# Fused four-layer kernel: the shared expert's up weights, the last row scatters and the first tile rows moved to other places of the program

## Chip, cores and metric

One core of one Trainium2 chip runs the whole kernel. The metric is the device time of one execution in microseconds (us), the median of three runs. The profile is of one more execution.

## What is computed

Four pre-norm layers on 2048 tokens of width 256 (8 sequences of 256). Each layer adds an attention and a feed-forward part to the residual `x`. The change touches the end of the last attention and the last feed-forward part, a mixture of 32 experts with a shared expert:

```python
scores = jax.nn.sigmoid(x @ gate_w)              # 2048 x 32
# all but the 2 best of 4 groups are masked out, 6 experts chosen of what is left
weights = weights / jnp.sum(weights, axis=-1, keepdims=True)
...
g = jax.lax.ragged_dot(xs, w_gate, group_sizes)  # rows sorted by expert
u = jax.lax.ragged_dot(xs, w_up, group_sizes)
d = jax.lax.ragged_dot(jax.nn.silu(g) * u, w_down, group_sizes)
...
shared = jax.nn.silu(x @ sw_gate) * (x @ sw_up) @ sw_down
return (expert_out + shared).reshape(B, S, H)
```

The expert hidden width is 176, that of the shared expert 352.

## The kernel before

The kernel is a row of stages. Each stage is one block in which the five engines run programs of their own, tied by semaphores; at its end (L606 for the attention, L2769 for the expert stage) every engine drains and all meet at a barrier, after which semaphores are cleared (L63) and a second barrier follows (L64).

**Last attention (`wide_attention_stage`, L606).** Its last 32 slots are numbered `s` = 0 to 31. Beside the attention they carry the routing of the next stage (`Dispatch`, L2388 on): as each sequence (batch, `b` = 0 to 7) is finished, its tokens are normed, turned on TensorE, multiplied with the router, limited to two groups, six experts chosen, and a place in a DRAM table of rows worked out. Batch `b` has its steps at fixed slots: statistics in slot 4(b+1)+1, norm +2, copy and logits +3, limit +4, choice and ranks +5, places +6. The rows (256 normed values, 32 gates and an id, 1216 bytes) are then scattered into DRAM by GpSimd, 12 indirect DMAs for a batch, three in each of the slots +6 to +9 (`pool_end`, L2519). The semaphores `sent` count them: `sent[0]` batches 0 to 3, `sent[1]` batches 4 and 5, `sent[2]` batch 6, `sent[3]` batch 7. Batch 5 has its scatters in slots 30 to 33, so six of the twelve stand in the attention's last two slots. The loads that the attention needs, and the routing's tables, are issued by SyncE in the norm stage ahead of it (`norm_stage`, L183).

**Expert stage (`routed_stage`, L2671 on).** It goes on with slots 32 to 41 while the shared expert runs. `in_order` (L2688) sets the order on TensorE, ScalarE and VectorE: four chunks `c` of 512 tokens by three pieces `k` of the hidden width, twelve steps `m` = 3c+k. In step `m` TensorE makes gate and up (`shared_up`, L2832), ScalarE the silu into `s_acted` (`shared_activate`, L2902), VectorE the product into `s_hidden` (`shared_gated`, L2964). One step after a chunk, TensorE makes its down product (`shared_down`, L2843) and VectorE adds it to `x` (L2971). Up of step `m` waits for the product of step m-2, since the banks are two.

Between these steps stands the routing. On VectorE the order is: `hook(32)`, product of step 0, `hook(33)`, product of step 1, and so on. `hook(33)` first waits for the four small tables (`steps`, `below`, `numbers`, `iota`) and casts `below` (L2935), then chooses batch 6's experts (L2608 to L2639) and takes batch 7's statistics (L2591, L2595). TensorE's `hook(33)` needs that choice (L2549), GpSimd's slot 33 needs those statistics (L2498, L2501) before its scatters. After batch 7's ranks three small products (`count`, L2811 to L2819) give each of 127 tiles of 128 rows its expert and its place (`expert_ready`).

`s_hidden` and `s_acted` lie in the part of `weights` where the attention kept its rows (`rows_at` on). So VectorE's product of step 3, the first into `s_hidden[1]`, waits for `sent[1]`:

```python
if c == 1 and k == 0:
    dve.wait_ge(dispatch.sent[1], all_sent(1))
```

and the expert weights of those columns come late, in four loads, each behind the semaphore that frees its place: behind `sent[2]`, `sent[3]`, the down products of chunk 2, and those of chunk 3.

**SyncE's order in the expert stage** (L2776 on): `shared` (up and down weights of the shared expert), the four tables, the expert weights' first 34048 columns, the four late loads, then for each tile a register load of its place and the load of its rows (L2791, L2792) into a ring of eight buffers that lie in `norm_ffn`, the normed and turned tokens that `shared_up` reads.

**The tiles.** `steps_of` (L2704) runs them in a pipeline of four: transpose (L2855), up (L2866), transpose of the hidden (L2874), down (L2883); GpSimd adds each product to one of two sums in DRAM (L3017). The first transpose waits for the rows and for all five weight loads.

Of the kernel before, what the change touches and what calls it, by code (L numbers as in the profile page):

```python
# [25 lines left out]
I32 = mybir.dt.int32  # L26
# [4 lines left out]
P = 128  # L31
B, S, C = 8, 256, 256
TILES = B * S // P
KT = C // P
# [310 lines left out]
def wide_attention_stage(core, cfg, w_in, consts_in, measured=False, dispatch=None):  # L345
# [15 lines left out]
    with Stage(core) as st:  # L361
# [236 lines left out]
        if dispatch:  # L598
# [5 lines left out]
                   + ([(staged_last, w_in[G - 1], last_w_loaded)] + dispatch.early_loads if dispatch else []), measured=measured, normed=normed)  # L604

        with nc.Block() as block:  # L606

            @block.sync
            def _(sp):
                def load_z(u):  # L610
                    need(sp, piece_done, (u.n - 1) * NP)
                    for part, source in enumerate((core.norm_t_high, core.norm_t_low)):
                        sp.dma_start(z[u.parity][part][:].bitcast(F32), source[:, :, bass.ds(u.b * S, S)].bitcast(F32))\
                            .then_inc(z_loaded[u.parity], 16)

# [26 lines left out]

                over_units(sp, work)
# [328 lines left out]
            def _(pool):  # L972
# [21 lines left out]
                def late_begin(s):  # L994
                    if s == HG:
# [5 lines left out]
                           end=lambda s: dispatch.pool_end(pool, s))  # L1001
# [1349 lines left out]
class RoutedExperts:  # L2351
# [3 lines left out]
    def __init__(self, experts, top, hidden, gated, act, groups, tiles, shared, sums):  # L2355
        self.E, self.top, self.H, self.gated, self.act = experts, top, hidden, gated, act
        self.groups, self.tiles, self.shared, self.sums = groups, tiles, shared, sums
        self.width = KT * hidden * (2 if gated else 1) + -(-hidden // P) * C
        self.row = -(-(C + experts + 1) // 16) * 16
        self.id_at, self.gates_at = self.row - 1, C  # L2360
        self.room = TILES * P
        assert self.row == BLANK
# [25 lines left out]
class Dispatch:  # L2388
# [13 lines left out]
    SENT = (4, 6, 7, 8)  # L2402

    def __init__(self, core, cfg, scratch, stack, rows_stack, router_in, earlier_in, base_in, token_in):
# [39 lines left out]
        self.count = 0  # L2444
        self.early_loads = [(self.router_w[:], router_in, self.loaded), (self.base[:], base_in, self.loaded),
                            (self.token[:], token_in, self.loaded), (self.earlier[:], earlier_in, self.loaded)]

# [220 lines left out]
def routed_stage(core, cfg, dispatch, rows_stack, weights_in, shared_in, tables_in, out):  # L2668
# [3 lines left out]
    RING, OUT_RING = 8, 6  # L2672
    x_bank, up_bank, h_bank, y_bank = bank[0:2], bank[2:4], bank[4:6], bank[6:8]
# [6 lines left out]
    shared_down_at = SB * 2 * KT * P  # L2680
    shared_width = shared_down_at + SB * C
# [42 lines left out]
    with Stage(core) as st:  # L2724
        rows_stack.close()
        weights = st.stack.enter_context(nc.sbuf_tensor(core.unique("weights"), [P, E * W], F32, side="right"))
        shared = st.sb("shared", [P, shared_width])
# [4 lines left out]
        again = Arena(shared, 0)  # L2732
        x_t = [again.take(P, [KT, P]) for _ in range(2)]
        acted = [again.take(P, [H]) for _ in range(2)]
        hidden = [again.take(P, [KL * P]) for _ in range(2)]
        hidden_t = [again.take(P, [KL, P]) for _ in range(2)]
        assert again.at <= shared_width
# [9 lines left out]
        iota, expert_of = st.sb("iota", [P, E]), st.sb("expert_of", [P, NT])  # L2747
        place = st.sb("place", [1, NT])
        expert_at, place_at = st.sb("expert_at", [1, NT], I32), st.sb("place_at", [1, NT], I32)
# [3 lines left out]
        shared_loaded, tables_loaded, weights_loaded = st.sem("shared_loaded"), st.sem("tables_loaded"), st.sem("weights_loaded")  # L2753
# [15 lines left out]
        with nc.Block() as block:  # L2769

            @block.sync
            def _(sp):
# [3 lines left out]
                sp.dma_start(shared[:], shared_in).then_inc(shared_loaded, 16)  # L2776
                for target, source in TABLES:
                    sp.dma_start(target[:], source).then_inc(tables_loaded, 16)
                load_weights(0, rows_at)
                for n in (2, 3):  # L2780
                    sp.wait_ge(dispatch.sent[n], all_sent(n))
                    load_weights(batch_rows(Dispatch.SENT[n - 1]), batch_rows(Dispatch.SENT[n]))
                sp.wait_ge(s_y_done, 2 * (CHUNKS - 1))
                load_weights(rows_at, rows_at + SB * CHUNK)
                sp.wait_ge(s_y_done, 2 * CHUNKS)
                load_weights(rows_at + SB * CHUNK, batch_rows(Dispatch.SENT[1]))
                sp.wait_ge(expert_ready, 1)
                for e in range(NT):
                    if e >= RING:
                        sp.wait_ge(added[(e - RING) % SUMS], landed(e - RING))  # L2790
                    at = sp.value_load(place_at[0:1, e:e + 1], min_val=0, max_val=E * cfg.room)  # L2791
                    sp.dma_start(tile_rows[e % RING], scratch.rows[bass.ds(at, P), :]).then_inc(row_loaded[e % RING], 16)  # L2792
# [13 lines left out]
            def _(pe):  # L2806
# [14 lines left out]
                def shared_up(c, k):  # L2821
                    m = c * SB + k
                    if m == 0:
                        pe.wait_ge(shared_loaded, 16)
                    if k == 0:
                        pe.wait_ge(dispatch.copied, (c + 1) * PER_CHUNK)
                    need(pe, s_hidden_ready, m - 1)
                    tokens = slice(c * CHUNK, (c + 1) * CHUNK)
                    for u, (to, done) in enumerate(((s_gate_bank, s_gate_done), (s_up_bank, s_up_done))):
                        for kt in range(KT):  # L2830
                            at = ((k * 2 + u) * KT + kt) * P
                            ins = nc.tensor.matmul(to[m % 2][:], shared[:, at:at + P], dispatch.norm_kt[:, kt, tokens],  # L2832
                                                   start=(kt == 0), stop=(kt == KT - 1))
                        ins.then_inc(done, 1)

                def shared_down(c):
                    pe.wait_ge(s_hidden_ready, (c + 1) * SB)
                    for j in range(TC // 2):
                        need(pe, shared_added, 2 * (c - 1) + j + 1)
                        for t in (2 * j, 2 * j + 1):  # L2840
                            for k in range(SB):
                                at = shared_down_at + k * C
                                ins = nc.tensor.matmul(y_bank[j][:, (t % 2) * C:(t % 2 + 1) * C], s_hidden[c % 2][:, k, t * P:(t + 1) * P],  # L2843
                                                       shared[:, at:at + C], start=(k == 0), stop=(k == SB - 1))
# [16 lines left out]
                def up(e):  # L2861
                    expert[e] = pe.value_load(expert_at[0:1, e:e + 1], min_val=0, max_val=(E - 1) * W)
# [59 lines left out]
            def _(dve):  # L2922
# [15 lines left out]
                def count(n):  # L2938
# [9 lines left out]
                    else:  # L2948
                        dve.wait_ge(numbers_done, 1)
                        nc.vector.tensor_scalar(expert_of[:], number_bank[:, 0:NT], float(E - 1), None, ALU.min)  # L2950
                        nc.vector.tensor_scalar(expert_at[:], number_bank[0:1, 0:NT], float(E - 1), float(W), ALU.min, ALU.mult)
                        after(nc.vector.tensor_tensor(place[:], numbers[0:1, :], number_bank[0:1, NT:2 * NT], ALU.subtract))
                        after(nc.vector.tensor_scalar(place[:], place[:], float(P), None, ALU.mult))
                        after(nc.vector.scalar_tensor_tensor(place[:], number_bank[0:1, 0:NT], float(cfg.room), place[:], ALU.mult, ALU.add))
                        nc.vector.tensor_scalar(place_at[:], place[:], float(E * cfg.room), None, ALU.min).then_inc(expert_ready, 1)
# [382 lines left out]
def four_layers_kernel(nc, d, out):  # L3338
# [8 lines left out]
    with ExitStack() as stack:  # L3347
# [17 lines left out]
        with ExitStack() as right:  # L3365
            rows_stack = ExitStack()
            dispatch = Dispatch(core, routed, routed_scratch, right, rows_stack, d["router_3"], d["earlier"], d["base_3"], d["token_3"])
# [191 lines left out]
```

## Time and profile before

| | us |
|---|---|
| runs | 3006.2, 2997.63, 3010.77 |
| median | 3006.2 |
| profiled execution | 3010.14 |
| its span, first to last instruction | 3008.3 |
| last attention's end to the first expert tile | 2571 to 2662 |
| 127 expert tiles | 2662 to 2980 |
| mean granted TensorE clock | 0.915 of full speed |

Over the whole span TensorE is busy 2607.2 us (87%), VectorE 1955.4 (65%), ScalarE 1547.4 (51%), GpSimd 915.0 (30%). A share over the span says little of the 91 us between the attention and the tiles, where the change lies. Times in the rows are us from the span's start. A row of the timeline has start, length, engine, line, operation, what it writes and reads, and in brackets the idle time before it with what ended it. PEld is TensorE's weight load, and a q behind an engine's name is its sequencer or, for SP, its DMA issues. "To landing" counts from a DMA's issue to its semaphore.

### The profile page before, as it was taken

To read this page: it belongs to the slowest core of one execution; us is meant where nothing else is said; L and a number is where in the kernel's file an instruction comes from. 1 tells how busy PE (TensorE), PEld (TensorE's weight loads), DVE (VectorE), ACT (ScalarE), POOL (GpSimd) and SP (SyncE) were. 2 spreads that over 40 slices of the span, in tenths; PEclk is the share of its full clock that TensorE was granted. 3 is DMA by queue.
4 is the path that set the end of the run, shared out by engine and by line. 5 is a ranking of instruction groups with operands and counts; after the bars stand their busy time and mean duration, and the time that the engine had idled before them with its cause. 6 is when DMAs were issued, how large, how long until landed. Compare 5 with 4: busy or idle time off the path is not lost. (4 is left out here: it accounts for less than half of the span.)

```text
span 3008.3 us, 64777 instructions
## 1 busy us (share of the span) xinstructions
PE 2607.2 (87%) x19821; PEld 2195.1 (73%) x19821; DVE 1955.4 (65%) x6103; ACT 1547.4 (51%) x4636; POOL 915.0 (30%) x820
## 2 busy tenths in 40 slices
PE   6984986699996699999967589999999989799996
PEld 5762554566664599999955489999999988467774
DVE  5667323688785688878863567777777788445554
ACT  5885221699995555555562344444554444223332
POOL 2110786201101422222226511111111144536664
PEclk8996755799998799999989799999999999899998
DMA  6003455899401111110114433233323234756777
GB/s 195 2 2 126 90 93 126 291 362 340 170 2 46 63 36 54 36 53 28 36 75 143 177 98 100 86 104 103 102 84 102 82 125 139 320 113 115 116 116 158
DMA packets 241445, 346.39 MB, mean 115 GB/s; under 512 B 30593, under 2 KB 208313, under 8 KB 238113
## 3 DMA queue, kind: packets, MB, share of 16 engines
q1 hardware_dynamic: 202208, 282.08, 29.0%
q0 software_dynamic: 38976, 61.11, 11.0%
q8 instruction: 131, 2.15, 0.3%
q14 instruction: 130, 1.06, 0.1%
HBM read 108.56 MB, written 150.64 MB: 86 GB/s over the span
## 5 line engine op out<-in xcount | busy, mean ns | idle before, releaser
L666 PE MATMUL bank<-norm_t_high,w 128*128 128x256 f32 (+1 forms) x2176 | 446.7, 287 | 8.3 <-DVE w L865 8.3
L830 ACT ACTIVATE probs<-bank,neg_max 128x256 f32<-128x256 f32 (+1 forms) x512 | 224.4, 443 | 407.9 <-DVE inv L946 398.6
L666 PEld LDWEIGHTS bank<-norm_t_high,w 128*128 128x128 f32 x2176 | 363.6, 194 | 9.0 <-issue 9.0
L1269 ACT ACTIVATE probs<-neg_scores,bound 128x256 f32<-128x256 f32 (+1 forms) x768 | 367.0, 486 | 3.8 <-DVE bound L1340 3.2
L666 PE MATMUL bank<-norm_t_low,w 128*128 128x256 f32 (+1 forms) x1088 | 310.2, 285 | 0.0
L1340 DVE CUSTOM_DVE_ANT_0 neg_scores<-bank,table 128x256 f32<-128x256 f32 (+1 forms) x768 | 261.7, 397 | 64.1 <-PE bank L1181 64.1
L981 POOL TENSOR_TENSOR summed<-turned 128x512 f32<-128x512 f32 x64 | 82.5, 1288 | 614.7 <-DVE turned L897 604.9
L726 PE MATMUL bank<-k,q 128*128 128x256 f32 (+1 forms) x1536 | 245.4, 296 | 0.0
L3017 POOL DMA_INDIRECT sums<-norm_ffn x127 | 197.3, 1553 | 156.7 <-ACT norm_ffn L2914 142.1
L952 DVE SCALAR_TENSOR_TENSOR x_sb<-bank,inv,x_sb 128x256 f32<-128x256 f32 (+1 forms) x512 | 224.3, 480 | 29.8 <-DVE inv L946 19.5
L838 ACT ACTIVATE probs_t<-bank 128x384 fp32r<-128x384 f32 (+1 forms) x256 | 139.5, 545 | 199.7 <-PE bank L736 199.5
L666 PE MATMUL bank<-w,out_t 128*128 128x256 f32 x1536 | 229.6, 285 | 11.3 <-DVE out_t L938 11.1
L753 PE MATMUL bank<-probs_t,v 128*128 128x256 f32 (+1 forms) x1536 | 218.2, 278 | 1.4 <-DVE probs_t L933 1.2
L666 PEld LDWEIGHTS bank<-w,out_t 128*128 128x128 f32 x1536 | 201.7, 190 | 15.3 <-DVE out_t L938 11.6
L666 PEld LDWEIGHTS bank<-norm_t_low,w 128*128 128x128 f32 x1088 | 211.4, 194 | 0.0
L1193 PE MATMUL bank<-ident_sb,probs 128*128 128x128 f32 x1408 | 194.7, 280 | 12.2 <-ACT probs_t L1276 11.9
L726 PEld LDWEIGHTS bank<-k,q 128*128 128x128 f32 x1536 | 197.2, 192 | 10.2 <-issue 0.2
L753 PEld LDWEIGHTS bank<-probs_t,v 128*128 128x128 f32 x1536 | 199.3, 190 | 3.4 <-DVE probs_t L933 2.9
L1193 PEld LDWEIGHTS bank<-ident_sb,probs 128*128 128x128 f32 x1408 | 157.0, 143 | 57.4 <-issue 30.4
L1377 POOL TENSOR_SCALAR k_placed<-k_t,place 128x512 f32<-128x512 f32 x48 | 74.3, 1563 | 391.4 <-ACT k_t L1243 391.4
L1348 DVE COPY probs_t<-bank 128x512 f32<-128x512 f32 (+1 forms) x192 | 123.6, 644 | 82.1 <-PE bank L1193 81.5
L2866 PE MATMUL bank<-weights,shared 128*128 x508 | 173.4, 464 | 1.6 <-issue 1.2
(439 smaller groups left out, 6037.7 us busy)
## 6 DMA issues: line engine op xcount, KB each, us to landing
rows<-blank SPq DMA_DIRECT2D x1, 77976.0 KB, 241.1
z<-norm_t_high SPq DMA_DIRECT2D x96, 256.0 KB, 2.5
z<-norm_t_low SPq DMA_DIRECT2D x96, 256.0 KB, 2.5
norm_ffn<-rows SPq DMA_DIRECT2D x127, 152.0 KB, 2.6
weights<-in_experts SPq DMA_DIRECT2D x1, 17024.0 KB, 49.3
q_turned<-halves SPq DMA_DIRECT2D x256, 64.0 KB, 2.0
k_turned<-halves SPq DMA_DIRECT2D x256, 64.0 KB, 2.0
rows<-in_attention SPq DMA_DIRECT2D x7, 1280.0 KB, 6.4
```

The source lines that it names most:

```text
L666: ins = nc.tensor.matmul(out, stationary(a), moving(c), start=(kt == 0 and m == 0), stop=(kt == n - 1 and m == 2))
L726: ins = nc.tensor.matmul(s[:, score_columns(causal, t)], qq[a][:, j, t * P:(t + 1) * P], kk[c][:, kj, 0:width], start=False, stop=(n == 2 ...
L753: ins = nc.tensor.matmul(o_bank[:, to], vv[a][:, kt, jv * P:(jv + 1) * P], pp[c][:, of], start=(kt == 0 and n == 0), stop=(kt == QT - 1 an ...
L830: ins = nc.scalar.activation(probs[j % 2][:, t, 0:width], s_bank[j % 2][:, score_columns(causal, t)], ACT.Exp, bias=neg_max[j % 2][:, t:t ...
L838: nc.scalar.activation(probs_t[j % 2][0][:], t_bank[:, 0:NB], ACT.Copy).then_inc(t_high, 1)
L952: ins = nc.vector.scalar_tensor_tensor(tile, y_bank[j % 2][:, t * C:(t + 1) * C], inv[j % 2][:, t:t + 1], tile, ALU.mult, ALU.add)
L1193: ins = nc.tensor.transpose(t_bank[g % 2][:, at:at + P], probs[q % 2][g][:, t, kt * P:(kt + 1) * P], core.ident[:])
L1269: ins = nc.scalar.activation(probs[q % 2][g][:, t, 0:width], neg_scores[g][:, t, 0:width], ACT.Exp, bias=bound[q % 2][:, g, t:t + 1], scal ...
L1340: ins = nc.vector.tensor_tensor_reduce(out=neg_scores[g][:, t, 0:width], in0=s_bank[g][:, t * S:t * S + width], in1=table[:, at:at + width ...
L1348: nc.vector.tensor_copy(probs_t[q % 2][g][:], t_bank[1][:, 0:NB]).then_inc(t_by_dve, 1)
L2866: ins = nc.tensor.matmul(up_bank[e % 2][:, 0:COLUMNS], x_t[e % 2][:, kt, :], weights[:, kt * COLUMNS:][:, bass.ds(expert[e], COLUMNS)], st ...
L3017: nc.gpsimd.indirect_dma_start(scratch.results[e % SUMS], bass.IndirectOffsetOnAxis(ids, 0), product[e % OUT_RING], None, compute_op=ALU.a ...
```

## The change

Five edits:

1. The shared expert's weights are split. The up part (`shared_up`, 128 x 1536, 768 KB) has a buffer of its own from the attention on and is loaded at the end of the norm stage's loads ahead of the last attention. The down part (`shared_down`, 128 x 768, 384 KB) is loaded first in the expert stage.
2. In the expert stage the big load of expert weights stands ahead of the four tables.
3. The scatters of slots 30 and 31 (`HELD = 2`) are issued by GpSimd at the start of the expert stage, ahead of those of slot 32.
4. SyncE loads the rows of the first five tiles before the last weight load, once the ups of chunks 0 to 2 are done. They lie in columns that chunk 3 does not read.
5. TensorE waits for the weights in the first tile's up and no longer in its first transpose. The second transpose stands ahead of that too.

```diff
@@ wide_attention_stage
-                   + ([(staged_last, w_in[G - 1], last_w_loaded)] + dispatch.early_loads if dispatch else []), measured=measured, normed=normed)
+                   + ([(staged_last, w_in[G - 1], last_w_loaded)] + dispatch.early_loads + dispatch.late_loads if dispatch else []), measured=measured, normed=normed)
...
-                           end=lambda s: dispatch.pool_end(pool, s))
+                           end=lambda s: dispatch.pool_end(pool, s) if s < dispatch.SLOTS * B - dispatch.HELD else None)
@@ Dispatch
+        self.shared = sb("shared_up", [P, cfg.shared_ups])
+        self.late_loads = [(self.shared[:], shared_in[:, 0:cfg.shared_ups], self.shared_loaded)]
@@ routed_stage
+    EARLY_ROWS = (TILES * P - 512) // ROW
-        shared = st.sb("shared", [P, shared_width])
+        downs = st.sb("shared_down", [P, cfg.shared_downs])
...
-                sp.dma_start(shared[:], shared_in).then_inc(shared_loaded, 16)
+                sp.dma_start(downs[:], shared_in[:, cfg.shared_ups:]).then_inc(downs_loaded, 16)
+                load_weights(0, rows_at)
                 for target, source in TABLES:
                     sp.dma_start(target[:], source).then_inc(tables_loaded, 16)
-                load_weights(0, rows_at)
...
                 load_weights(rows_at, rows_at + SB * CHUNK)
+                sp.wait_ge(expert_ready, 1)
+                sp.wait_ge(s_up_done, (CHUNKS - 1) * SB)
+                for e in range(EARLY_ROWS):
+                    load_rows(e)
                 sp.wait_ge(s_y_done, 2 * CHUNKS)
                 load_weights(rows_at + SB * CHUNK, batch_rows(Dispatch.SENT[1]))
-                sp.wait_ge(expert_ready, 1)
-                for e in range(NT):
+                for e in range(EARLY_ROWS, NT):
...
 def transpose_rows(e):
-                    if e == 0:
-                        pe.wait_ge(expert_ready, 1)
-                        pe.wait_ge(zeroed, 1)
-                        pe.wait_ge(weights_loaded, 16 * WEIGHT_LOADS)
...
 def up(e):
+                    if e == 0:
+                        pe.wait_ge(expert_ready, 1)
+                        pe.wait_ge(zeroed, 1)
+                        pe.wait_ge(weights_loaded, 16 * WEIGHT_LOADS)
...
-                for s in range(FIRST, LAST + 4):
-                    dispatch.pool_begin(pool, s)
+                for s in range(FIRST - Dispatch.HELD, LAST + 4):
+                    if s >= FIRST:
+                        dispatch.pool_begin(pool, s)
                     dispatch.pool_end(pool, s)
```

Two places show how instructions move. The first is SyncE at the start of the expert stage (`shared` and `shared_down` are the shared expert's weights, `in_experts` the experts', `place_at` the tiles' places). Before:

```order
L2776 DMA shared<-in_shared 128x2304
L2778 DMA steps<-in_steps 32x16
L2778 DMA below<-in_below 32x32
L2778 DMA numbers<-in_numbers 32x127
L2778 DMA iota<-in_experts_iota 128x32
L2774 DMA weights<-in_experts 128x4x8512
L2774 DMA weights<-in_experts 128x608 x2
L2774 DMA weights<-in_experts 128x1536
L2774 DMA weights<-in_experts 128x2112
L2791 TENSOR_LOAD place_at
```

The same place in the changed kernel:

```order
L2781 DMA shared_down<-in_shared 128x768
L2779 DMA weights<-in_experts 128x4x8512
L2784 DMA steps<-in_steps 32x16
L2784 DMA below<-in_below 32x32
L2784 DMA numbers<-in_numbers 32x127
L2784 DMA iota<-in_experts_iota 128x32
L2779 DMA weights<-in_experts 128x608 x2
L2779 DMA weights<-in_experts 128x1536
L2789 TENSOR_LOAD place_at
```

The load of 128x4x8512 stood behind the tables and now stands ahead of them, and five tiles' rows stand ahead of the load of 128x2112. The second place is GpSimd at the boundary between the two stages (the branch at L606 is the attention's end). Before:

```order
L2498 TENSOR_SCALAR var_eps<-meanvar 128x2
L2501 TENSOR_TENSOR rstd<-var_eps,minus_half 128x2
L2519 DMA rows<-rows,slot 65664x304 x9
L606 UNCONDITIONAL_BRANCH
L63 ISA
L3008 UNCONDITIONAL_BRANCH
L2519 DMA rows<-rows,slot 65664x304 x3
L2498 TENSOR_SCALAR var_eps<-meanvar 128x2
L2501 TENSOR_TENSOR rstd<-var_eps,minus_half 128x2
L2519 DMA rows<-rows,slot 65664x304 x27
```

The same place in the changed kernel:

```order
L2503 TENSOR_SCALAR var_eps<-meanvar 128x2
L2506 TENSOR_TENSOR rstd<-var_eps,minus_half 128x2
L2524 DMA rows<-rows,slot 65664x304 x3
L606 UNCONDITIONAL_BRANCH
L63 ISA
L3021 UNCONDITIONAL_BRANCH
L2524 DMA rows<-rows,slot 65664x304 x9
L2503 TENSOR_SCALAR var_eps<-meanvar 128x2
L2506 TENSOR_TENSOR rstd<-var_eps,minus_half 128x2
L2524 DMA rows<-rows,slot 65664x304 x27
```

Six scatters have crossed the boundary: nine stand ahead of slot 33's first instruction where three stood.

## Rows read from the trace of the kernel before

**Rows 1.** Stretches (us, busy time and count by engine, granted clock, DMA share, GB/s).

```profile
2571.00:2582.00 11.00, 0.00 (x0) 0.00 (x0) 2.27 (x14) 1.54 (x2) 2.87 (x3) 0.58 0.47 166
2582.00:2591.00 9.00, 8.96 (x16) 3.85 (x17) 2.80 (x15) 1.19 (x2) 0.00 (x0) 0.76 0.97 413
2700.00:2980.00 280.00, 278.71 (x1337) 207.73 (x1336) 140.28 (x554) 88.03 (x223) 172.46 (x112) 1.00 0.70 114
```

**Rows 2.** Chain that ended last, 2576 to 2662: start, length, what.

```profile
2576.47 5.52 DMA shared<-in_shared
...
2582.04 5.87 PE bank L2832 x8
...
2588.03 0.69 DVE weights L2964
2588.72 0.08 DVE below_bf L2935
...
2595.31 14.33 DMA rows<-rows,slot
...
2616.48 0.20 PE bank L2549
...
2656.57 3.87 DMA norm_ffn<-rows
...
2661.93 2.71 PE bank L2866 x4
```

**Rows 3.** Drains at L606, the attention's end (ns min/median/max, start).

```profile
L606 POOLq DRAIN  x1: 12969/12969/12969, 2562.6 to 2562.6; - x1
...
L606 DVEq DRAIN  x1: 859/859/859, 2570.6 to 2570.6; - x1
```

**Rows 4.** Timeline of GpSimd: third and last scatter of the last nine.

```profile
2561.05 0.96 POOL L2519 DMA_INDIRECT rows<-rows,slot  x1 [0.30 <-issue]
...
2569.17 0.96 POOL L2519 DMA_INDIRECT rows<-rows,slot  x1 [0.30 <-issue]
```

**Rows 5.** DMA issues of SyncE: count, KB each, median us to landing.

```profile
rows<-blank SPq DMA_DIRECT2D x1, 77976.0 KB, 241.1
...
weights<-in_experts SPq DMA_DIRECT2D x1, 17024.0 KB, 49.3
...
steps<-in_steps SPq DMA_DIRECT2D x1, 2.0 KB, 5.0
```

**Rows 6.** Line L2384, the two writes issued behind rows<-blank (2176 KB each).

```profile
L2384 SPq DMA_DIRECT2D sums<-blank x2: 7083/120346/233609, 547.7 to 781.3; - x2
...
DMA to landing us min/median/max: 18.4/132.3/246.2
```

**Rows 7.** Timeline of SyncE: rows<-blank, then two issues of the expert stage.

```profile
546.81 0.80 SPq L2380 DMA_DIRECT2D rows<-blank  x1
...
2576.47 0.35 SPq L2776 DMA_DIRECT2D shared<-in_shared  x1
2576.87 0.42 SPq L2778 DMA_DIRECT2D steps<-in_steps  x1
```

**Rows 8.** DMA queues, 2582 to 2609: packets, MB, share of 16 engines.

```profile
q1 hardware_dynamic: 349, 10.80, 92.9%
q0 software_dynamic: 235, 0.78, 7.1%
```

**Rows 9.** Timeline of TensorE, 2582 to 2605.

```profile
2582.04 9.29 PE L2832 MATMUL bank<-norm_ffn,shared 128*128 128x512 f32 x16 [11.62 <-DMA shared<-in_shared]
2591.16 0.19 PE L2549 MATMUL bank<-chosen_bf,earlier_bf 128*128 128x64 bf16 x1
...
2604.68 3.60 PE L2832 MATMUL bank<-norm_ffn,shared 128*128 128x512 f32 x8
```

**Rows 10.** Weight loads (L2774) of 2655 to 2656, the last of five.

```profile
L2774 SPq DMA_DIRECT2D weights<-in_experts x1: 327/327/327, 2655.2 to 2655.2; - x1
...
DMA to landing us min/median/max: 4.8/4.8/4.8
```

**Rows 11.** Timeline of SyncE, norm stage ahead of the last attention, first z.

```profile
1718.32 0.33 SPq L183 DMA_DIRECT2D tables<-in_rotation  x1
...
1721.39 0.43 SPq L183 DMA_DIRECT2D earlier<-in_earlier  x1
1731.16 0.66 SPq L613 DMA_DIRECT2D z<-norm_t_high  x1
```

More of the change, by code:

```diff
@@ L2360, in __init__ @@
         self.id_at, self.gates_at = self.row - 1, C
-        self.room = TILES * P
+        self.room, self.shared_ups, self.shared_downs = TILES * P, -(-shared // P) * 2 * KT * P, -(-shared // P) * C
         assert self.row == BLANK
@@ L2402, with __init__ @@
     SENT = (4, 6, 7, 8)
-    def __init__(self, core, cfg, scratch, stack, rows_stack, router_in, earlier_in, base_in, token_in):
+    HELD = 2
+    def __init__(self, core, cfg, scratch, stack, rows_stack, router_in, earlier_in, base_in, token_in, shared_in):
         nc = core.nc
@@ L2731, in routed_stage @@
         assert free.at <= KT * TILES * P
-        again = Arena(shared, 0)
+        again = Arena(dispatch.shared, 0)
         x_t = [again.take(P, [KT, P]) for _ in range(2)]
+        hidden = [again.take(P, [KL * P]) for _ in range(2)]
         acted = [again.take(P, [H]) for _ in range(2)]
-        hidden = [again.take(P, [KL * P]) for _ in range(2)]
+        assert again.at <= cfg.shared_ups
+        again = Arena(downs, 0)
         hidden_t = [again.take(P, [KL, P]) for _ in range(2)]
-        assert again.at <= shared_width
+        assert again.at <= cfg.shared_downs
         room = Arena(weights, rows_at)
@@ L2746, in routed_stage @@
         over, tiles_of, past = st.sb("over", [E, TILES]), st.sb("tiles_of", [E, 1]), st.sb("past", [E, 1])
-        iota, expert_of = st.sb("iota", [P, E]), st.sb("expert_of", [P, NT])
-        place = st.sb("place", [1, NT])
-        expert_at, place_at = st.sb("expert_at", [1, NT], I32), st.sb("place_at", [1, NT], I32)
+        iota, expert_of, place = st.sb("iota", [P, E]), st.sb("expert_of", [P, NT])[:], st.sb("place", [1, NT])[:]
+        expert_at, place_at = st.sb("expert_at", [1, NT], I32)[:], st.sb("place_at", [1, NT], I32)[:]
         picked = st.sb("picked", [P, E])
         gate = st.sb("gate", [P, RING])
-        shared_loaded, tables_loaded, weights_loaded = st.sem("shared_loaded"), st.sem("tables_loaded"), st.sem("weights_loaded")
+        tables_loaded, weights_loaded, downs_loaded = st.sem("tables_loaded"), st.sem("weights_loaded"), st.sem("downs_loaded")
         chain, ready, counts_done, tiles_ready, past_done = st.sem("chain"), st.sem("ready"), st.sem("counts_done"), st.sem("tiles_ready"), st.sem("past_done")
@@ L2831, in shared_up @@
                             at = ((k * 2 + u) * KT + kt) * P
-                            ins = nc.tensor.matmul(to[m % 2][:], shared[:, at:at + P], dispatch.norm_kt[:, kt, tokens],
+                            ins = nc.tensor.matmul(to[m % 2][:], dispatch.shared[:, at:at + P], dispatch.norm_kt[:, kt, tokens],
                                                    start=(kt == 0), stop=(kt == KT - 1))
@@ L2837, in shared_down @@
                     pe.wait_ge(s_hidden_ready, (c + 1) * SB)
+                    if c == 0:
+                        pe.wait_ge(downs_loaded, 16)
                     for j in range(TC // 2):
@@ L2841, in shared_down @@
                             for k in range(SB):
-                                at = shared_down_at + k * C
+                                at = k * C
                                 ins = nc.tensor.matmul(y_bank[j][:, (t % 2) * C:(t % 2 + 1) * C], s_hidden[c % 2][:, k, t * P:(t + 1) * P],
-                                                       shared[:, at:at + C], start=(k == 0), stop=(k == SB - 1))
+                                                       downs[:, at:at + C], start=(k == 0), stop=(k == SB - 1))
                         ins.then_inc(s_y_done, 1)
                 def transpose_rows(e):
-                    if e == 0:
-                        pe.wait_ge(expert_ready, 1)
-                        pe.wait_ge(zeroed, 1)
-                        pe.wait_ge(weights_loaded, 16 * WEIGHT_LOADS)
                     pe.wait_ge(row_loaded[e % RING], 16 * (e // RING + 1))
@@ L2949, in count @@
                         dve.wait_ge(numbers_done, 1)
[L2950 to L2955, printed above, removed]
+                        nc.vector.tensor_scalar(expert_of, number_bank[:, 0:NT], float(E - 1), None, ALU.min)
+                        nc.vector.tensor_scalar(expert_at, number_bank[0:1, 0:NT], float(E - 1), float(W), ALU.min, ALU.mult)
+                        after(nc.vector.tensor_tensor(place, numbers[0:1, :], number_bank[0:1, NT:2 * NT], ALU.subtract))
+                        after(nc.vector.tensor_scalar(place, place, float(P), None, ALU.mult))
+                        after(nc.vector.scalar_tensor_tensor(place, number_bank[0:1, 0:NT], float(cfg.room), place, ALU.mult, ALU.add))
+                        nc.vector.tensor_scalar(place_at, place, float(E * cfg.room), None, ALU.min).then_inc(expert_ready, 1)
                 def shared_gated(c, k):
@@ L3366, in four_layers_kernel @@
             rows_stack = ExitStack()
-            dispatch = Dispatch(core, routed, routed_scratch, right, rows_stack, d["router_3"], d["earlier"], d["base_3"], d["token_3"])
+            dispatch = Dispatch(core, routed, routed_scratch, right, rows_stack, d["router_3"], d["earlier"], d["base_3"], d["token_3"],
+                                d["shared_3"])
             wide_attention_stage(core, wide[3], d["attention_3"], [d["rotation"]], measured=True, dispatch=dispatch)
```

11 lines of the change are left out of this document (6 added, 5 removed).

## Prediction

> **What bounds the kernel now.** I read the stretches first, to see which part of the span the change can touch. The tiles run with TensorE busy 278.71 of 280 us [rows 1]; nothing in the change makes a tile's work shorter. Ahead of them are 91 us in which the engines wait for each other and for DMA, and there every edit lies. So I read the chain that ended last through that stretch, then the drains at the boundary, then the DMA queues.
>
> The chain [rows 2] shows four things. It begins with the load of `shared`, 5.52 us in which TensorE has nothing. Then comes the first up, a product on VectorE, and `below_bf`, which starts at 2588.72 directly behind that product: the tables had long landed. From 2595.31 it waits 14.33 us for the last scatter of batch 5, and goes on with batch 7's ranks on TensorE at 2616.48. It ends in a load of rows, 3.87 us, and the first tile's up at 2661.93. Ahead of 2576 stand the drains [rows 3]: VectorE's ends at 2570.6 + 0.86 = 2571.5, GpSimd's at 2562.6 + 12.97 = 2575.6. The barrier waits for GpSimd alone, 4.1 us.
>
> **Part by part.** The sum is made against the profiled execution, 3010.14 us (span 3008.3), which is 3.9 us above the median of 3006.2; I put the sum on the median at the end.
>
> *Six scatters past the boundary.* GpSimd's last scatter is issued by 2569.17 + 0.96 = 2570.13 and its drain ends 5.5 us later [rows 3, 4]. Without the last six, the last is done issuing at 2562.01 [rows 4]; with the same 5.5 us the drain ends at 2567.5, ahead of VectorE's 2571.5. The barrier then waits for VectorE: **-4.1 us**. Bounds: 0, if the drain is long for another reason, and -4.1, since VectorE is next. SyncE's first issue moves from 2576.47 to 2572.4. What the six cost in the new stage comes below.
>
> *Up weights early.* The 768 KB join the end of seven loads issued from 1718.32 to 1721.39; the next issue on that queue is at 1731.16 [rows 11]. At the rate of the expert load, 17024 KB in 49.3 us [rows 5], 768 KB take 2.2 us, and the gap of 9.8 us covers them and what is before them: 0. If that cover were gone, the first load of `z` would be up to 2.2 us late. TensorE no longer waits 5.5 us at the start of the expert stage. That would be a gain of 5.5 us, if nothing behind it waited for something else. Something does.
>
> *Tables behind the big load.* This is the largest term. `hook(33)` on VectorE waits for all four tables. They now stand on SyncE's queue behind 17024 KB. Does a DMA wait for one issued ahead of it on that queue? The trace has the case: a write of 77976 KB issued at 546.81 lands after 241.1 us, at 787.9 [rows 5, 7]. A write of 2176 KB issued at 547.7 lands after 246.2 us, at 793.9, though its twin, issued at 781.3, needed 18.4 [rows 5, 6]. So it waited for the whole of the large one. The tables themselves agree: 2 KB took 5.0 us behind the 1152 KB of `shared` [rows 5], from 2576.87 [rows 7] to 2581.9, when `shared` landed too.
>
> When does the big load end? Before, SyncE's issues from 2576.47 on, 1152 + 38 + 17024 = 18214 KB, had all landed at 2578.78 + 49.3 = 2628.1, after 51.6 us. Now 384 + 17024 + 38 = 17446 KB: 51.6 x 17446 / 18214 = 49.4 us, from 2572.4: **the tables land at 2621.8**. `below_bf` had its turn at 2588.72, so VectorE stands still until 33.1 us later than before, and that holds the gain of the barrier already. TensorE's ranks of batch 6 and GpSimd's last three scatters of batch 5 both need what VectorE does behind the wait, so all three stop. Bounds: the two queues moved (10.80 + 0.78) MB in 27 us, 429 GB/s with the engines 100% busy [rows 8]; the 17.9 MB at that rate take 42 us and 2 us to start, landing at 2616.4 (+27.7); above, the full 51.6 us, 2624.0 (+35.3). I take 33.1, from the load itself.
>
> The Trainium skill (DMA: Bandwidth & Descriptors, section Specifications) gives a fabric ceiling of 435 GB/s. By that the load would take an estimated 41 us and the stall would end near 2615; the trace shows no such rate for a whole load (17024 KB in 49.3 us, 354 GB/s), and the measurement decides.
>
> *From the wait to the end of the shared expert.* The scatter wait of 14.33 us goes. The reason it was long is the same load: between 2582 and 2609 the scatters' queue moved 0.78 MB, five scatters of 128 x 1216 bytes, beside 10.80 MB [rows 8], that is 5.4 us for each. Now the three last scatters of batch 5 are issued when the load is over. Counted from `below_bf`, the third is issued at +6.6 (2595.31 - 2588.72), and should land some 4 us later. The nine ahead of it need 9 x 5.4 = 49 us beside the load, which lasts 49: they are gone too. What bounds then is TensorE. Before, batch 7's ranks came 27.8 us behind `below_bf` [rows 2]. Its work in between: ranks of batch 6 at +2.4 [rows 9], from there 13.5 us to step 4's up at 2604.68 [rows 9], and steps 4 and 5 at 3.6 us each, 23.1 us in all. But TensorE has then been idle for some 35 us. After its idle 11.62 us the clock of the next stretch was granted at 0.76, between its levels of 1.2 and 2.4 GHz [rows 1], and the first eight products took 5.87 us where the next eight took 9.29 - 5.87 = 3.42 [rows 2, 9]: +2.4. So 25.6 instead of 27.8: **-2.2 us**. Bounds: -4.7 with no loss of clock, +2.5 if it stays low for twice that work or the backlog of scatters holds on.
>
> *First tile.* Five tiles' rows are fetched while chunk 3 runs, and the first transposes come straight behind the last down product. The up then waits for the last weight load, 2655.2 + 4.8 = 2660.0 [rows 10], where it now starts at 2661.93 [rows 2]: **-1.9 us**. Bounds: 0, and -1.9, since that load has to land. The fetches are behind two waits on SyncE, with only the last weight load behind them, and have some 10 us to be issued: 0.
>
> Sum: 33.1 - 2.2 - 1.9 = +29.0 us, or 3039 us for the profiled execution and **3035 us** on the median of 3006.2.
>
> **Rivals.**
>
> *A: small loads pass the large one, but the scatters don't.* The Trainium skill (DMA: Bandwidth & Descriptors, section Queues, rings and completion order) states that completion is not FIFO per issuing engine; by this rule the tables need not wait. As a mechanism of this kernel: they land in about 5 us [rows 5], VectorE goes on at once, and the next wait is for `sent[1]`. Twelve scatters of batch 5 now stand beside the load instead of six. At 5.4 us each [rows 8] nine are through when the load ends at 2621.8, and the rest by about 2624, where before the wait ended at 2609.64: +14, with the first tile's -1.9 +12: 3018 us. Against it speak the 246.2 us of a small write behind a large one [rows 6]. The same section says that each engine consumes its ring in order, which is what those rows show.
>
> *B: faster.* As A, but the scatters' landing is a delay and not a rate, 14.3 us behind the last issue however many there are. The stage starts 4.1 us earlier, step 0's up 9.6 us earlier (2582.04 against 2572.4); GpSimd issues nine scatters from 2573.0, one each 0.96 + 0.30 us [rows 4], until 2584.4, the third after them is issued near 2588.0 and lands at 2602.3, 7.3 us before 2609.64; with -1.9 it is -9.2: 2997 us. It decides if tables issued behind the large load land within 15 us. Rows 8 speak against its second half, rows 6 against its first.
>
> *C: the same stall, but longer.* The wait is there, and beside it the load runs slower or the clock stays low: 35.3 + 2.5 = +37.8, 3044 us.
>
> **How the numbers follow.** My forecast with its bounds, 27.7 - 4.7 - 1.9 = +21 to 35.3 + 2.5 = +38, has 0.89, C as its upper end within it; A 0.06; B 0.04; 0.01 is left for a change that does nothing measurable. A measurement of this kernel can tell about 0.5%, 15 us, from no change: slower begins at 3021. Slower 0.88, since a hundredth of the forecast's case may fall short of it; A and the rest within 0.5%, 0.07; faster 0.05. The runs before spread over 13 us, so I add 5 us at either end: 3006.2 + 21 - 5 = 3022 to 3006.2 + 38 + 5 = 3049. A and B lie outside with 0.1.
>
> **What the profile would show.** Right: GpSimd's drain at L606 ends ahead of VectorE's and the stage starts about 4 us earlier; TensorE runs steps 0 and 1 at once and then has nothing for some 35 us; VectorE's cast of `below` waits for the DMA of the tables, which take about 49 us to land; batch 6's ranks come near 2624; no wait of VectorE for scatters of over 3 us; the first tile's up starts about 5 us behind the last down product and near 2691. Wrong: the tables land within 10 us, or the chain holds a scatter in place of the tables; the drain still ends 5 us behind VectorE's, which would take the barrier's term away.

## The result, and the profile after

The changed kernel takes 3033.12 us (median of six runs, 3024.36 to 3038.18); the kernel before, run beside it, 3004.46 us (six runs, 2997.63 to 3010.77). The ratio is 1.0094 [1.0073, 1.0114]: slower by 28 us, against a forecast of +29.0 and 3035 us. The profiled execution took 3033.7 us, its span 3031.9.

The stretches of after, with the columns of [rows 1]:

```profile
2571.00:2582.00 11.00, 2.57 (x6) 0.78 (x5) 0.00 (x0) 0.60 (x1) 4.12 (x5) 0.84 0.97 412
2584.00:2620.00 36.00, 3.96 (x7) 1.78 (x8) 4.95 (x28) 1.28 (x3) 2.39 (x4) 0.51 0.78 334
2620.00:2630.00 10.00, 10.00 (x43) 6.81 (x42) 2.44 (x6) 2.89 (x4) 7.56 (x9) 1.00 0.31 120
2700.00:2980.00 280.00, 278.59 (x1335) 207.33 (x1334) 140.77 (x557) 87.90 (x222) 172.50 (x112) 1.00 0.69 115
```

The tiles run as before, busy 278.59 of 280 us. New is a hole from 2574 to 2614 in which TensorE, ScalarE and VectorE do nothing and GpSimd only issues the last two of its nine scatters, by 2576.3. In the 36 us from 2584 TensorE is busy 3.96 us and VectorE 4.95, all of it at the end.

The chain that ended last shows what the hole waits for; it answers to [rows 2]:

```profile
2568.27 45.87 DMA iota<-in_experts_iota
2614.16 0.17 DVE below_bf L2948
...
2616.05 0.23 PE bank L2554
2616.33 5.16 PE bank L2843 x8
...
2671.31 5.46 PE bank L2856 x24
2676.79 4.76 DMA weights<-in_experts
2681.54 0.93 issue
2682.48 2.71 PE bank L2879 x4
```

`iota`, 16 KB, needs 45.87 us from its issue, and no scatter stands in the chain any more. The waits of 2560 to 2700 (us in total, times, longest) say who stood still:

```profile
DVE below_bf L2948 <- DMA iota<-in_experts_iota: 43.2, 1, 43.2
PE bank L2554 <- DVE seen L2644: 42.5, 1, 42.5
POOL var_eps L2503 <- DVE meanvar L2600: 40.7, 1, 40.7
```

One wait of VectorE at `hook(33)` holds TensorE (batch 6's ranks) and GpSimd (batch 7's statistics) for as long. SyncE's timeline shows why the tables are late, as [rows 7] for before:

```profile
2564.57 0.36 SPq L2781 DMA_DIRECT2D shared_down<-in_shared  x1
2564.98 1.53 SPq L2779 DMA_DIRECT2D weights<-in_experts  x1
2566.56 0.53 SPq L2784 DMA_DIRECT2D steps<-in_steps  x1
...
2568.27 0.53 SPq L2784 DMA_DIRECT2D iota<-in_experts_iota  x1
```

All were issued within 3.7 us, the big load ahead of the tables. And the drains at L606, as [rows 3]:

```profile
L606 POOLq DRAIN  x1: 9517/9517/9517, 2548.2 to 2548.2; - x1
...
L606 DVEq DRAIN  x1: 859/859/859, 2562.9 to 2562.9; - x1
```

GpSimd's ends at 2557.7, ahead of VectorE's at 2563.8, where before it ended 4.1 us behind.

### The profile page after: what moved, and what is told of

It reads as the page before. It is cut to its first block and busy times, and to the rows that moved or that the text cites. A ratio compares the mean times of both kernels' runs of the same rounds, so it can differ in the third digit from the quotient of the medians.

```text
span 3031.9 us, 64778 instructions
## 1 busy us (share of the span) xinstructions
PE 2602.4 (86%) x19820; PEld 2189.6 (72%) x19821; DVE 1955.5 (64%) x6103; ACT 1548.5 (51%) x4636; POOL 916.4 (30%) x820
## 3 DMA queue, kind: packets, MB, share of 16 engines
q1 hardware_dynamic: 202352, 282.08, 28.7%
## 5 line engine op out<-in xcount | busy, mean ns | idle before, releaser
L2879 PE MATMUL bank<-weights,shared_up 128*128 x508 | 174.9, 467 | 6.9 <-DMA weights<-in_experts 5.3
```

The costliest lines, as they stand in the source:

```text
L2879: ins = nc.tensor.matmul(up_bank[e % 2][:, 0:COLUMNS], x_t[e % 2][:, kt, :], weights[:, kt * COLUMNS:][:, bass.ds(expert[e], COLUMNS)], st ...
```

## The experiments

Ratios are against the kernel before, run beside each version on the same chip, with a 95% interval; us in brackets are the ratio's distance from 1 times some 3004. "Stage" is the time from the end of VectorE's drain to the first tile's up: 90.5 us before (2571.46 to 2661.93), 118.7 after (2563.76 to 2682.48). It comes from one profiled execution of each version and differs from what the ratio gives by up to 4 us.

**The tables ahead of the big load again, all else as in the change.**

```diff
-                load_weights(0, rows_at)
                 for target, source in TABLES:
                     sp.dma_start(target[:], source).then_inc(tables_loaded, 16)
+                load_weights(0, rows_at)
```

> The change with the four tables back ahead of the big weight load; all else as changed. Theory (queue order holds the tables, and scatters get through at 5.4 us each beside the load): the wait of below_bf for the tables is gone, and VectorE's product of step 3 waits for twelve scatters of batch 5 until about the load's end, 50 us into the stage; +12 us on the kernel before (ratio 1.004), some 17 us less than the change. Rival 1 (the tables would be late in either order, since the load fills the engines): below_bf still waits some 40 us, ratio 1.009 as the change. Rival 2 (a scatter's landing is a delay behind its issue, not a rate): scatter wait under 10 us, 9 us faster than the kernel before, ratio 0.997.

Measured: 1.0038 [1.0025, 1.0052] (+11), as expected; stage 102.7 us. So 17 of the 28 us come from the tables' place. The rest is a scatter wait, which the tables' wait had covered (waits, then the chain):

```profile
DVE weights L2977 <- DMA rows<-rows,slot: 34.7, 1, 34.7
```
```profile
2578.74 34.76 DMA rows<-rows,slot
```

**The tables behind the big load, alone, in the kernel before.**

```diff
                 sp.dma_start(shared[:], shared_in).then_inc(shared_loaded, 16)
+                load_weights(0, rows_at)
                 for target, source in TABLES:
                     sp.dma_start(target[:], source).then_inc(tables_loaded, 16)
-                load_weights(0, rows_at)
```

> The kernel before with one edit: the tables behind the big weight load. Theory: below_bf waits for the load's end, 51.6 us behind SyncE's first issue instead of 12.2 us, so +39 us there, less 2 for the scatter wait that goes: +37 us, ratio 1.012. Rival 1 (the loss of the change comes from the held scatters or from the split of the shared weights, the tables are free): ratio 1.000, below_bf not late.

Measured: 1.0095 [1.0077, 1.0112] (+29), stage 122.6 us. This edit alone gives the whole loss; with it in place, the other four together add nothing that the ratios separate. Its chain:

```profile
2567.62 45.23 DMA iota<-in_experts_iota
```

The landing at 2612.85 is 47.8 us behind SyncE's first issue (2565.01). I had expected +37 (ratio 1.012), which lies outside the interval; the stage grew by 32.1 us. Of the 5 us between, 3.8 are the load: I had taken 51.6 us as before. It had 18214 KB as before, but only three scatters beside it (0.47 MB in place of 2.38), since GpSimd's others wait behind VectorE too. Some 1.6 us more were saved between `below_bf` and the last down product (57.4 us, before 61.0, where I had taken off 2).

**Two slots' scatters held over the boundary, alone, in the kernel before.**

```diff
+    HELD = 2
...
-                           end=lambda s: dispatch.pool_end(pool, s))
+                           end=lambda s: dispatch.pool_end(pool, s) if s < dispatch.SLOTS * B - dispatch.HELD else None)
...
-                for s in range(FIRST, LAST + 4):
-                    dispatch.pool_begin(pool, s)
+                for s in range(FIRST - Dispatch.HELD, LAST + 4):
+                    if s >= FIRST:
+                        dispatch.pool_begin(pool, s)
```

> The kernel before with one edit: the scatters of slots 30 and 31 issued in the expert stage. Theory: the barrier ends 4 us earlier, but twelve scatters instead of six now stand beside the load at 5.4 us each, so the product of step 3 waits until about 50 us into the stage: +16 us at that wait, ratio 1.005. Rival 2 (landing is a delay): the barrier's 4 us stay a gain and the scatter wait does not grow, ratio 0.998 to 0.999.

Measured: 1.0035 [1.0020, 1.0050] (+11), stage 104.2 us. The wait for the scatters, in the waits:

```profile
DVE weights L2965 <- DMA rows<-rows,slot: 31.3, 1, 31.3
```

It ends 51.0 us after SyncE's first issue; in the first experiment 50.4, before 33.2. I had expected it 16 us later than before, counted from VectorE's drain; it was 13.7. With twelve scatters of batch 5 beside the load instead of six, the wait lasts until the load is nearly through: here the load landed at 2614.8 (2565.67 + 49.1), the last scatter at 2614.15. So this run alone can't tell a rate of scatters from a wait for the load's end. The changed kernel's nine can: all had landed by 2605.8, 8.3 us ahead of the tables behind the load. The landing is a matter of how many scatters there are.

**Tables first and no scatters held**: what is left is the early up weights and the early rows.

```diff
# against the first experiment
-    HELD = 2
+    HELD = 0
```

> The change with the tables ahead of the load and no scatters held (HELD = 0): what is left is the up weights loaded early and the first rows fetched early. Theory (scatters are a rate beside the load): six scatters from 0.7 us into the stage at 5.4 us each end 33 us in, as before, though step 0's up starts 5.5 us earlier; only the first tile's 1.9 us is gained, ratio 0.9994. Rival 2 (landing is a delay of 14 us behind the last issue, which is 5.5 us earlier): -5.5 - 1.9 = -7.4 us, ratio 0.9975.

Measured: 0.9974 [0.9962, 0.9986] (-8), stage 84.5 us. Faster than I had expected (0.9994): I had counted six scatters at 5.4 us each from the stage's start, 33 us. The wait ended 28.05 us after SyncE's first issue (chain):

```profile
2584.99 14.96 DMA rows<-rows,slot
```

The wait from the third scatter's issue is 14.96 us where it was 14.33 [rows 2]. In both kernels batch 5's last three scatters find the queue empty: the three ahead of them, issued in the expert stage, had landed by 2590.9 before (last issue 2579.7, at most 11.2 us) and by 2581.5 here. So what they need counts from their own issue: 8.8, 11.5 and 14.3 us before, 9.3, 12.0 and 15.0 here, which makes them land some 4.1 us apart. That issue is earlier because step 0's up no longer waits 5.5 us for its weights. Against the first experiment, holding the six costs 19 us by the ratios.

**The tables on ScalarE's queue, big load first, scatters held.**

```diff
# against the change
-                for target, source in TABLES:
-                    sp.dma_start(target[:], source).then_inc(tables_loaded, 16)
...
+                for target, source in TABLES:
+                    act.dma_start(target[:], source).then_inc(tables_loaded, 16)
                 in_order(hook, shared_activate, lambda c: None, lambda n: None)
```

> The change with the four tables issued by ScalarE, on its own DMA queue, at the time the big load runs on SyncE's queue; nothing else moved. Theory (it is the place in SyncE's queue that holds the tables): some 14 small descriptors for each DMA engine, each behind one piece of the load (0.7 us), so the tables land about 10 us into the stage and the kernel goes as with the tables first: held scatters bound it, ratio 1.004. Rival 1 (the load fills the engines, so that nothing small gets through in any queue): below_bf waits some 45 us, ratio 1.009.

Measured: 1.0039 [1.0023, 1.0056] (+12), as with the tables first; stage 101.3 us. The waits and the DMA queues of 2563 to 2592 (packets, MB, share; q1 is SyncE's, q0 GpSimd's, q10 ScalarE's):

```profile
DVE below_bf L2948 <- DMA iota<-in_experts_iota: 18.7, 1, 18.7
...
DVE weights L2977 <- DMA rows<-rows,slot: 15.7, 1, 15.7
```
```profile
q1 hardware_dynamic: 432, 10.20, 84.0%
q0 software_dynamic: 243, 0.79, 6.7%
q10 hardware_dynamic: 288, 0.04, 0.8%
```

The tables land at 2589.8, 25 us after SyncE's first issue and not 49.6: it was mostly their place on SyncE's queue that held them. But they did not come in the 10 us that I had expected: 288 small packets, 18 for each of 16 engines, took 25 us, some 1.4 us each. I had 14 of them at 0.7 us, a figure that no row shows. From 2565 to 2589.8 SyncE's queue moved 9.55 MB, of which some 9.2 are the big load's, about 270 pieces of 34 KB: nearly one piece for each small packet. It cost nothing here, since the scatter wait behind it became shorter by the same.

**The big load behind `sent[1]`.**

```diff
# against the first experiment
+                sp.wait_ge(dispatch.sent[1], all_sent(1))
                 load_weights(0, rows_at)
```

> The change with the tables first and the big load issued only when batch 5's scatters have landed (SyncE waits for sent[1]). Theory: with nothing beside them the twelve scatters land 20 us into the stage, TensorE bounds the shared expert and ends it some 68 us in; but the load ends 70 us in and the scatters of batches 6 and 7 stand beside it, so the last two places of weights come near 80 us: first tile up 82 us in, where before it was 85.5, and the stage starts 4 us earlier: -7 us, ratio 0.9975. Rival 2 (scatters do not compete with the load): the scatter wait would not shrink and the load alone be late, ratio above 1.000.

Measured: 0.9987 [0.9977, 0.9996] (-4), stage 88.0 us. VectorE waits for a scatter no more: `sent[1]` was complete when the load was issued at 2583.58, 18.3 us after SyncE's first issue, with all twelve scatters behind the boundary. Without the load beside them they are a small cost. But it is 3 us less than I had expected (-7, ratio 0.9975). The load ends at 2633.6, and the scatters of batches 6 and 7 now stand beside it. The last of them (chain):

```profile
2613.76 25.63 DMA rows<-rows,slot
```

It lands at 2639.39. SyncE waits for it before it issues the late weights, then the five early rows, and only at 2646.17 the last weights, though the shared expert's last down product had ended at 2635.0. The first tile's up waits 6.62 us for them.

**A quarter of the load first (4256 KB), the rest behind `sent[1]`.**

```diff
# against the first experiment
-        WEIGHT_LOADS = 5
+        WEIGHT_LOADS = 6
...
-                load_weights(0, rows_at)
+                load_weights(0, rows_at // 4)
+                sp.wait_ge(dispatch.sent[1], all_sent(1))
+                load_weights(rows_at // 4, rows_at)
```

> As the run before it, but a quarter of the big load is issued at once and the other three behind sent[1]. Theory: the quarter ends 12 us in, the last three scatters of batch 5 are issued at about 16 us and land within 5 us, the rest of the load takes 36 to 45 us and ends near 60, batches 6 and 7 have their scatters through by some 66: first tile up about 75 us into a stage that starts 4 us earlier, -14 us, ratio 0.995. Rival 2: no better than 0.9975.

Measured: 0.9961 [0.9946, 0.9976] (-12, expected -14), stage 80.0 us. VectorE's scatter wait is 4.9 us. What is late next, in SyncE's timeline and TensorE's:

```profile
2629.43 4.80 SPq L2792 DMA_DIRECT2D norm_ffn<-rows  x5
2634.27 0.43 SPq L2779 DMA_DIRECT2D weights<-in_experts  x1
```
```profile
2641.42 2.71 PE L2881 MATMUL bank<-weights,shared_up 128*128 x4 [7.77 <-DMA weights<-in_experts]
```

The shared expert's last down product ended at 2632.07, and the last weight load, free to go from then on, stood behind the issues of five early rows until 2634.27: 2.2 us of delay that the change had put on SyncE's way. The first up comes 9.35 us behind that product's end, before 6.78.

**No early rows**, twice: with tables first and none held, and with the quarter first.

```diff
-    EARLY_ROWS = (TILES * P - 512) // ROW
+    EARLY_ROWS = 0
```

> Tables first, no scatters held, and no rows fetched early (EARLY_ROWS = 0): against the kernel before only the early up weights are left. Theory: the early rows are worth 1 us (in the changed kernel the first up came 11.2 us behind the start of the last down product, before 12.2), so this is 1 us slower than the run with them and ratio 0.9978; a rival that gives the early rows the whole gain of that run expects 1.000.

> The quarter-first kernel with no rows fetched early. There the last weight load was issued 2.2 us behind the last down product's end, because SyncE was still issuing the five early rows, and the first tile's up came 9.4 us behind that end. Theory: without them the load is issued at once and the first up comes 6.8 us behind, as in the kernel before: 2.5 us less, ratio 0.9953 to the kernel before. A rival that gives the early rows a gain of their own expects 1 to 2 us more, 0.9968.

Measured: 0.9974 [0.9964, 0.9985], stage 86.7 us, the same ratio as with early rows; the first tile's edit is worth nothing that the ratio shows. The traces have 1 us for it: from the last down's start to the first up 12.27 us without, 11.32 with the early rows. With the quarter first, 0.9948 [0.9935, 0.9960], 2987.37 us (median of six runs), stage 77.4 us, the last weights issued 0.1 us behind the last down product's end instead of 2.2. That is the shortest of all versions, 16 us below the kernel before run beside it and, by the two ratios, some 44 below the changed one. Its interval meets that of the quarter with early rows (0.9946 to 0.9976), so this last step is a direction that the trace explains, not one that the ratios separate. In TensorE's timeline its first up comes 6.80 us behind the last down product's end (2628.64), as I had expected and as in the kernel before (6.78):

```profile
2623.18 5.45 PE L2858 MATMUL bank<-shared_down,weights 128*128 128x256 f32 x24 [0.84 <-DVE weights L2979]
...
2635.44 2.71 PE L2881 MATMUL bank<-weights,shared_up 128*128 x4 [0.27 <-DVE shared_up L2991]
```

## Why the prediction was right, by its own steps

The terms are measured from VectorE's drain end, 2571.46 before and 2563.76 after. The first two rows are contained in the third.

| step | forecast | measured |
|---|---|---|
| barrier | -4.1 | -4.2 |
| big load and tables, from SyncE's first issue | 49.4 | 49.6 |
| `below_bf` later, the barrier's gain in it | +33.1 | +33.1 |
| `below_bf` to batch 7's ranks | -2.2 | -3.8 |
| batch 7's ranks to the last down product | 0 | 0.0 |
| first tile | -1.9 | -1.1 |
| sum | +29.0 | +28.2 |

**Barrier: right.** From VectorE's drain end to SyncE's first issue it is now 0.8 us (2563.76 to 2564.57), before 5.0 (2571.46 to 2576.47). GpSimd's drain ends 4.9 us behind its last scatter (2551.81 + 0.96), before 5.5; either way VectorE is the last.

**Tables: right in size and cause.** 2614.14 - 2564.57 = 49.57 us. That it came within 0.2 us of the forecast is in part luck: the term was scaled by SyncE's bytes alone, and the same reckoning was 3.8 us too long for the tables moved alone, where fewer scatters stood beside the load. The write that waited 246.2 us behind a large one [rows 6] carried this term, and the same happened to 2 to 16 KB. The experiment on ScalarE's queue shows that it is the queue and not only the engines' load, which the two writes alone could not tell apart. The Trainium skill (DMA: Bandwidth & Descriptors, section Queues, rings and completion order) has completion not FIFO per issuing engine; nothing of that is seen for these loads. Its other sentence, that each engine consumes its ring in order, agrees: 49.6 us on SyncE's queue, 25 on another. The 429 GB/s bound did not come. It was the rate of both queues, put on the load alone: the 17446 KB came at 360 GB/s, both queues together at 390.

**The wait to batch 7's ranks: right in sign, 1.6 us short.** They come 24.0 us behind `below_bf` (2638.14 - 2614.16), forecast 25.6, before 27.8. TensorE's timeline, as [rows 9]:

```profile
2616.14 5.35 PE L2843 MATMUL bank<-norm_ffn,shared_up 128*128 128x512 f32 x8
...
2631.28 7.03 PE L2843 MATMUL bank<-norm_ffn,shared_up 128*128 128x512 f32 x16
2638.14 0.19 PE L2554 MATMUL bank<-chosen_bf,earlier_bf 128*128 128x64 bf16 x1
```

The clock was mis-sized a little: granted at 0.51 from 2584 to 2620, about its level of 1.2 GHz, it is 1.00 in the stretch from 2620. The first eight products take 5.16 us in the chain, 1.7 more than the 3.44 of the next eight, for which I had 2.4. The other 0.9 us: batch 6's ranks begin 1.9 us behind `below_bf` and not 2.4, and the steps stand closer. TensorE was idle for 42.5 us and not for "some 35": steps 0 and 1 came sooner, which the prediction's own start at 2572.4 gives. The sum did not need that figure. The nine scatters were through before the load ended, as the step assumed: the slowest landed 30.4 us after its issue, by 2605.8 at the latest.

**First tile: mechanism right, 0.8 us short, and the gain not kept in this execution.** The weights landed 10.2 us behind the last down product's start, and the first up starts 0.93 us behind the landing, which the step had at 0: from the last down's start it is 11.17 us, before 12.24. Then the second tile's up takes 2.53 us,

```profile
2685.40 2.53 PE L2879 MATMUL bank<-weights,shared_up 128*128 x4
```

where it took 1.38 before, because the clock of 2685 to 2688 was granted at 0.54 (0.85 in 2664 to 2667 before). The first tile's down product comes 18.30 us behind the last shared down's start, before 18.27. It need not be so: with the tables first and none held the second up took 1.35 us at a granted 0.97, and that down product came at 17.34, against 18.29 without early rows. So there 1 us was kept. The two ratios of 0.9974 can't show it, with intervals of over 3 us to either side. In the sum, the 0.8 us missing here and the 1.6 us gained over the forecast above half cancel.

**The up weights: no cost, as said.** The first load of `z` is issued 9.8 us behind that of `earlier` in both kernels (1721.39 to 1731.16 before, 1717.13 to 1726.91 after). Their gain was hidden by the tables' wait in the changed kernel. The two versions with the tables first and none held show it: step 0's up starts 5.3 us earlier after VectorE's drain, and the scatter wait ends 3.8 to 5.1 us earlier.

**The rivals.** A (+12, 3018 us) is what the kernel does as soon as the tables don't wait: +11 with the tables first, +12 on ScalarE's queue. Its 5.4 us for a scatter were too many, twelve took 2563.76 to 2613.50, 4.1 each; its end is right since twelve took about as long as the load. B's second half, a landing that is a delay however many scatters there are, falls for twelve (34.7 and 31.3 us). Its 14.3 us hold for the three that find the queue empty (14.33 and 14.96), though even these land one by one, 4.1 us apart. I had read [rows 8] as a rate that runs without a break from the stage's start; in the fourth experiment that made my expectation too high by some 5 us. C did not come: the load ran no slower.

One thing the sum can't hold: the profiled spans differ by 23.6 us, not 28.2. The stages ahead ended 7.7 us earlier in after's execution than in before's. That is no gain of the change: with only the tables moved they ended 11.5 us earlier (2559.96), though the code ahead of the stage was that of before. The tiles took 3.0 us longer (349.4 and 346.4 us from the first up to the end): -7.7 + 28.2 + 3.0 = 23.5. The medians of six runs, 28.7 us apart, lie close to the stage's 28.2.

## What to carry to other kernels

Before a large load is put ahead of small ones on a queue, look for who waits for the small ones: here 38 KB behind 17 MB stopped three engines for 41 to 43 us, and putting the small ones ahead of it again gave back 17 us. A transfer taken off one wait (the drain, 4 us) and put beside a large load can cost four times that, and the worst wait hides the next one; so undo edits one at a time and in pairs, since here one edit alone gave +29 and another alone +11, and both with all the others +28. The better way was to cut the large load in two, with the urgent scatters in between.

## What the runs showed that I had not expected

- A load's time depends on the scatters beside it, not on its bytes alone: the same 18214 KB took 47.8 us beside 0.47 MB of scatters and 51.6 beside 2.38 MB. Both queues together moved 399 and 408 GB/s; 390 in the changed kernel (49.6 us).
- Small packets on a third queue beside a large load and scatters: some 1.4 us for each, nearly one piece of the load between two of them, 25 us for four tables of 38 KB.
- With the queues otherwise quiet, twelve scatters were landed within 18.3 us of SyncE's first issue; beside the load they took 50.
- The first tile's up starts 0.93 us after its weights' landing (0.91 to 0.94 in the other versions where it waits for them), with nothing in between that the profile shows. The first shared up of before starts 0.05 us after its landing (2581.99 to 2582.04). Behind the first wait, and not behind the second, the program has a register load of the tile's expert; that this takes the time is likely, not shown.
- What is gained early the clock can take back: the first tile's up came 1.1 us sooner, and the next one lasted 1.15 us longer at a granted 0.54. It varies: 1.35 to 2.56 us in the six versions with early rows, 1.35 to 2.06 in the five without. One profiled execution of each does not tell what sets it.
